# The weights of a ternary feed-forward go into their rounded tile by another DMA queue, and a raw copy is loaded for the test on them

**Profiler page.** The page is one execution under the profiler, slowest core; times in us unless marked ns, Lnnn a source line. Parts: engine busy times, 40 slices in busy tenths (PEclk is TensorE's granted clock), DMA queues, the critical chain, the costliest instruction groups (busy, mean ns, idle before and its releaser), DMA issues.

```text
span 111.7 us, 1812 instructions; the slowest of 8 cores (107.1 to 111.7 us)
## 1 busy us (share of the span) xinstructions
PE 100.0 (89%) x667; PEld 71.8 (64%) x667; DVE 80.9 (72%) x147; ACT 62.6 (56%) x74; POOL 39.4 (35%) x40
## 2 busy tenths in 40 slices
PE   4957699968799999999999999999999999999830
PEld 4724497736776656666666654578688888887720
DVE  2499349999999899894132308259999999995930
ACT  5000845896699898988888889522224242424000
POOL 8279069960510384371109801010970130000000
PEclk9996559999999999999999999999999999999995
DMA  2989700021214231223940000200000000000050
GB/s 67 169 232 310 236 28 0 23 70 45 58 47 104 57 74 29 70 50 82 321 119 1 0 6 0 70 24 0 0 0 6 0 0 0 0 0 0 6 185 21
DMA packets 3901, 7.01 MB, mean 63 GB/s; under 512 B 688, under 2 KB 1968, under 8 KB 3632
## 3 DMA queue, kind: packets, MB, share of 16 engines
q1 hardware_dynamic: 3888, 6.84, 22.6%
HBM read 4.22 MB, written 0.52 MB: 42 GB/s over the span
## 4 chain that ended last, share of the span: by engine, by line
PE 72%; DVE 11%; DMA 8%; ACT 2%; SPq 1%; issue 1%
PE ring L674 27%; PE ring L603 18%; PE pair L634 16%; DMA staged<-in_weights 8%; DVE hf L284 4%; PE pair L573 3%; DVE mid_lo L278 2%; PE misc L646 2%; PE ring L588 2%; PE misc L653 2%; DVE x_nat L269 1%; DVE queries_turned L261 1%; ACT w_hi L476 1%; PE pair L559 1%; PE misc L688 1%
## 5 line engine op out<-in xcount | busy, mean ns | idle before, releaser
L506 ACT ACTIVATE probs<-ring,shift 128x1024 f32<-128x1024 f32 x32 | 35.4, 1117 | 5.1 <-PE ring L603 2.1
L518 ACT ACTIVATE hf<-ring,small 128x512 f32<-128x512 f32 x16 | 11.0, 690 | 21.5 <-PE ring L674 21.5
L634 PE MATMUL pair<-probs,v_aug 128*32 128x256 f32 x256 | 20.2, 391 | 0.0
L603 PE MATMUL ring<-mid_hi,mid_lo 128*128 128x256 f32 x96 | 17.5, 305 | 0.1
L603 PEld LDWEIGHTS ring<-mid_hi,mid_lo 128*128 128x128 f32 x96 | 13.1, 191 | 6.8 <-issue 5.8
L174 POOL TENSOR_TENSOR staged<-staged,w_hi 128x2048 f32<-128x2048 f32 (+2 forms) x4 | 13.1, 3281 | 10.2 <-DVE w_hi L316 10.2
L329 DVE STREAM_TRANSPOSE o_tok<-pair 128x512 f32<-128x512 f32 x8 | 5.7, 715 | 14.9 <-PE pair L634 14.9
L182 POOL TENSOR_TENSOR o_nat<-o_tok,o_inv 128x128 f32<-128x128 f32 x8 | 4.3, 539 | 28.3 <-DVE o_inv L331 28.3
L674 PE MATMUL ring<-up_hi,w_hi 128*128 128x512 f32 x32 | 13.6, 425 | 0.0
L674 PE MATMUL ring<-mid_lo,w_hi 128*128 128x512 f32 x32 | 12.6, 395 | 0.0
L674 PE MATMUL ring<-mid_hi,w_hi 128*128 128x512 f32 x32 | 12.6, 394 | 0.0
(11 more groups left out here) (97 smaller groups left out, 170.1 us busy)
## 6 DMA issues: line engine op xcount, KB each, us to landing
staged<-in_weights SPq DMA_DIRECT2D x2, 1024.0 KB, 9.5
mid_hi<-queries_turned SPq DMA_DIRECT2D x24, 64.0 KB, 2.0
x_nat<-in_x SPq DMA_DIRECT2D x2, 256.0 KB, 3.5
staged<-in_weights SPq DMA_DIRECT2D x1, 512.0 KB, 9.3
y_sum<-in_xT SPq DMA_DIRECT2D x1, 512.0 KB, 12.7
mid_lo<-queries_turned SPq DMA_DIRECT2D x8, 64.0 KB, 2.0
small<-in_small SPq DMA_DIRECT2D x1, 281.0 KB, 7.1
staged<-in_weights SPq DMA_DIRECT2D x1, 256.0 KB, 2.8
```

What stands on the lines that cost most here:

```text
L506: nc.scalar.activation(probs[:, n % E_RING, half].rearrange("p g m -> p (g m)"), ring[:, 2 * half:2 * half + 2].rearrange("p g n -> p (g n)"),
L518: nc.scalar.activation(hf[:, n % 8], ring[:, n % 4], ACT.Gelu, scale=scales[:, (2 + layer) * KB + b:(2 + layer) * KB + b + 1]).then_inc(se ...
L603: last = nc.tensor.matmul(ring[:, g, c * POS:(c + 1) * POS], kt[:, s % K_RING, h, c * P:(c + 1) * P], q_spread[s % Q_RING][:, g, h * POS:( ...
L634: last = nc.tensor.matmul(out, v_aug[:, s % 2, h, c, g], probs[:, n % E_RING, g // 2, g % 2, c * POS:(c + 1) * POS], start=(c == 0), stop= ...
```

**Old kernel.**

| | us |
|---|---|
| time, median of 3 runs (range) | 113.13 (113.03 to 113.14) |
| the profiled execution: span of the slowest core (0) | 111.7 |
| spans of the other cores | 107.1 to 111.4 |
| chain that ended last: TensorE / VectorE / DMA / ScalarE | 72% / 11% / 8% / 2% |

**Computes.**

```python
xn = layernorm(x)                                    # x: (32, 256, 128) float32
q = xn @ wq.T + bq; heads = q.reshape(16, 32, 256, 8)  # keys and values are the queries
attn = softmax(heads @ heads.T / sqrt(128)) @ heads
a = attn.reshape(...) @ wu.T + bu
h = silu(xn @ w1.T * s1) * (xn @ w2.T * s2)          # 128 -> 512, weights are -1, 0 or 1
h = gelu(h @ h1.T * s3)                              # 512 -> 512
h = gelu(h @ h2.T * s4)                              # 512 -> 512
out = x + a + h @ w3.T * s5                          # 512 -> 128
```

**Patch.** Section 0 is loaded from DRAM straight into `w_hi` by GpSimd's DMA queue, once the first half of x has landed; sections 1 to 3 follow on that queue after GpSimd's squares. TensorE waits for these loads. The rounding on ScalarE and VectorE and the subtraction on GpSimd are gone. A raw copy of each section is loaded on SyncE's queue after the spreading of queries 0, 1, 2 and 3, and VectorE takes the largest absolute value of the low 16 bits of its words at s = 5, 6, 7 and in the second hidden layer. The general program reads the raw copy. `silu_out` becomes a part of `probs`, and `staged` becomes `raw`, which holds all sections.

```diff
 @block.sync
-            load_weights(0)
-            load_weights(1)
             sp.dma_start(y_sum[:], io["xT"]).then_inc(sem["xT_loaded"], 16)
             for s in range(SUBS):
                 spread_queries(s)
-                if s == SUBS - 2:
-                    load_weights(2)
-            load_weights(3)
+                if s < len(SECTIONS):
+                    load_raw(s)
 @block.gpsimd
+            def load_weights(n):
+                first, end = SECTIONS[n]
+                pool.dma_start(w_hi[:, first:end], io["weights"][:, first:end]).then_inc(sem[f"w_loaded{n}"], 16)
             pool.memset(mid_hi[:, 0].bitcast(F32), 0.0).then_inc(sem["spread_cleared"], 1)
+            pool.wait_ge(sem["x_loaded0"], 16)
+            load_weights(0)
             pool.wait_ge(sem["const_set"], 1)
...
             square_norms(0)
             square_norms(1)
-            weight_remainders(0)
+            load_weights(1)
+            load_weights(2)
+            load_weights(3)
             pool.wait_ge(sem["gated"], TILES * KB)
...
-                if s == SUBS - 4:
-                    weight_remainders(1)
-            weight_remainders(2)
-            weight_remainders(3)
 @block.vector
-            def round_weights(n): ...
-            def judge_remainders(n): ...
+            def judge_weights(n):
+                first, end = SECTIONS[n]
+                dve.wait_ge(sem[f"raw_loaded{n}"], 16)
+                low_halves = raw[:, first:end].bitcast(I16).rearrange("p (w two) -> p w two", two=2)[:, :, 0]
+                nc.vector.tensor_reduce(out=mem["low_bits"][:, n:n + 1], in_=low_halves, axis=AX.X, op=ALU.max, apply_absolute_value=True
+                                        ).then_inc(sem["weights_judged"], 1)
...
-                if s == 1:
-                    round_weights(1)
-                if s == 2:
-                    judge_remainders(0)
                 if s == SUB + 1:
                     features_out(0)
-                if s == SUBS - 1:
-                    judge_remainders(1)
+                if s >= SUBS - 3:
+                    judge_weights(s - SUBS + 3)
...
-                    round_weights(2)       # n == 8
-                    round_weights(3)       # n == 13
-                    judge_remainders(2)    # n == 17
-                    judge_remainders(3)    # n == 18
-                    worst_remainder()
+                    judge_weights(3)       # n == 17
+                    worst_low_bits()
 @block.scalar
-            round_up_weights()
             xn_whole(0)
 @block.tensor
-                    pe.wait_ge(sem["w_rounded"], layer + 2)
+                    pe.wait_ge(sem[f"w_loaded{layer + 1}"], 16)
```

More of the change, by code:

```diff
@@ L10 @@
 I32 = mybir.dt.int32
+I16 = mybir.dt.int16
 ACT = mybir.ActivationFunctionType
@@ L50 @@
 SECTIONS = (W1, H1), (H1, H2), (H2, W3), (W3, WCOLS)
-STAGE = KB * HID
 SCALES, BIAS_U = 0, 4 * KB + 1
@@ L75, in fast @@
     x_nat, xn_nat, xn_hi, xn_lo, xn_full = mem["x_nat"], mem["xn_nat"], mem["xn_hi"], mem["xn_lo"], mem["xn_full"]
-    staged, w_hi = mem["staged"], mem["w_hi"]
-    hf, silu_out = mem["hf"], mem["silu_out"]
+    raw, w_hi = mem["raw"], mem["w_hi"]
+    hf, silu_out = mem["hf"], mem["probs"][:, E_RING - 1].rearrange("p h g n -> p (h g) n")
     up_hi, up_lo, mid_hi, mid_lo = mem["up_hi"], mem["up_lo"], mem["mid_hi"], mem["mid_lo"]
@@ L94, in gate_slot @@
         return pair if k % GATE_SLOTS == 2 else ring[:, 2 * (k % GATE_SLOTS):2 * (k % GATE_SLOTS) + 2]
-    def section(n):
-        first, end = SECTIONS[n]
-        return staged[:, n % 2, 0:end - first], w_hi[:, first:end]
     with nc.Block() as block:
@@ L107, in _, with load_raw @@
             sp.dma_start(mem["small"][:], io["small"]).then_inc(sem["small_loaded"], 16)
-            def load_weights(n):
+            def load_raw(n):
                 first, end = SECTIONS[n]
-                if n >= 2:
-                    sp.wait_ge(sem["remainders_judged"], n - 1)
-                sp.dma_start(staged[:, n % 2, 0:end - first], io["weights"][:, first:end]).then_inc(sem[f"w_loaded{n}"], 16)
+                sp.dma_start(raw[:, first:end], io["weights"][:, first:end]).then_inc(sem[f"raw_loaded{n}"], 16)
             def spread_queries(s):
@@ L168, in square_norms @@
                     nc.gpsimd.tensor_tensor(to, heads[:, :, 0:half], heads[:, :, half:2 * half], ALU.add).then_inc(sem["squared"], 1)
[L171 to L174, removed]
             def normalise(s):
@@ L358, in split_low, with worst_low_bits @@
                 nc.vector.tensor_tensor(lo[:, u, b], hf[:, n % 8], hi[:, u, b].bitcast(F32), ALU.subtract).then_inc(sem["h_lo_done"], 1)
-            def worst_remainder():
-                dve.wait_ge(sem["remainders_judged"], len(SECTIONS))
-                nc.vector.tensor_reduce(out=mem["largest"][:, 1:2], in_=mem["remainders"][:], axis=AX.X, op=ALU.max).then_inc(sem["worst_ready"], 1)
+            def worst_low_bits():
+                dve.wait_ge(sem["weights_judged"], len(SECTIONS))
+                nc.vector.tensor_reduce(out=mem["largest"][:, 1:2], in_=mem["low_bits"][:], axis=AX.X, op=ALU.max).then_inc(sem["worst_ready"], 1)
             def raise_flag():
@@ L445, in _ @@
                     add_attention(0)
-                    round_weights(2)
                 if n == 11:
                     add_attention(1)
-                if n == 13:
-                    round_weights(3)
             for n in range(16, 24):
@@ L454, in _ @@
                 if n == 17:
-                    judge_remainders(2)
-                if n == 18:
-                    judge_remainders(3)
-                    worst_remainder()
+                    judge_weights(3)
+                    worst_low_bits()
                 if n == 21:
@@ L470, in load_table @@
                 nc.scalar.activation(mem["table_row"][:], mem["ones_row"][0:1, 0:1], function).then_inc(sem["tables_loaded"], 1)
[L473 to L476, removed]
             def xn_high(u):
@@ L682, in down @@
                 if n == 0:
-                    pe.wait_ge(sem["w_rounded"], 4)
+                    pe.wait_ge(sem["w_loaded3"], 16)
                     pe.wait_ge(sem["o_turned"], SUBS)
@@ L699, in _ @@
             q_product(1)
-            pe.wait_ge(sem["w_rounded"], 1)
+            pe.wait_ge(sem["w_loaded0"], 16)
             for k in range(TILES * KB):
@@ L752, in general_programs @@
     xn, scales, y_sum = mem["xn_full"], mem["scales"], mem["y_sum"]
-    up_weights = mem["x_nat"][:].rearrange("p u s e -> p (u s e)")
-    hidden_weights = mem["staged"][:].rearrange("p n w -> p (n w)")
-    down_weights = mem["xn_nat"][:, 0].rearrange("p s e -> p (s e)")
+    raw = mem["raw"]
     hidden_a = mem["hf"][:].rearrange("p (u b) t -> p u b t", u=TILES)
     hidden_b = mem["probs"][:, 0:TILES].rearrange("p u i j t -> p u (i j) t")
-    gate_out = mem["silu_out"][:, 0]
+    gate_out = mem["probs"][:, E_RING - 1, 0, 0]
     heads, values = mem["queries_turned"][:, 0].rearrange("p (h n) -> p h n", h=HALVES), mem["v_aug"][:, 0, 0, :, 0]
@@ L779, in sync @@
         with sp.If(flag != 0):
-            for to, first, end in ((up_weights, W1, H1), (hidden_weights, H1, W3), (down_weights, W3, WCOLS)):
-                sp.dma_start(to, io["weights"][:, first:end]).then_inc(s_("weights_loaded"), 16)
             sp.dma_start(y_sum[:], io["xT"]).then_inc(s_("xT_loaded"), 16)
@@ L790, in gpsimd @@
         with pool.If(flag != 0):
-            pool.wait_ge(s_("weights_loaded"), 16 * 3)
             pool.memset(values, 1.0).then_inc(s_("ones_set"), 1)
@@ L800, in up @@
             for half, at in enumerate((W1, W2)):
-                last = nc.tensor.matmul(ring[:, half], up_weights[:, at + b * P:at + (b + 1) * P], xn[:, u], start=True, stop=True)
+                last = nc.tensor.matmul(ring[:, half], raw[:, at + b * P:at + (b + 1) * P], xn[:, u], start=True, stop=True)
             last.then_inc(s_("up_done"), 1)
@@ L809, in hidden @@
                 pe.wait_ge(s_("gelu_done"), n)
-            h, at = ((hidden_a, 0), (hidden_b, H2 - H1))[layer]
+            h, at = ((hidden_a, H1), (hidden_b, H2))[layer]
             for i in range(KB):
-                last = nc.tensor.matmul(ring[:, 0], hidden_weights[:, at + i * HID + b * P:at + i * HID + (b + 1) * P], h[:, u, i],
+                last = nc.tensor.matmul(ring[:, 0], raw[:, at + i * HID + b * P:at + i * HID + (b + 1) * P], h[:, u, i],
                                         start=(i == 0), stop=(i == KB - 1))
@@ L819, in down @@
             for i in range(KB):
-                last = nc.tensor.matmul(pair[:, u], down_weights[:, i * P:(i + 1) * P], hidden_a[:, u, i], start=(i == 0), stop=(i == KB - 1))
+                last = nc.tensor.matmul(pair[:, u], raw[:, W3 + i * P:W3 + (i + 1) * P], hidden_a[:, u, i], start=(i == 0), stop=(i == KB - 1))
             last.then_inc(s_("down_done"), 1)
@@ L867, in tensor @@
         with pe.If(flag != 0):
-            pe.wait_ge(s_("weights_loaded"), 48)
```

(10 more changed lines are left out.)

**Predicted.** Behind 29 us ScalarE's exponentials, then TensorE's matmuls were taken to set the pace, so only the head gains: 0.7 + 1.0 + 0.9 = 2.6 us, less 0.3 us, giving 113.1 - 2.3 = 110.8 us, range 108.3 to 113.4 us.

**Outcome.** Slower: a run takes 6.6% more time than it did.

The changed kernel takes 121.24 us (120.11 to 121.86) against 113.13 us, a ratio of 1.066 with a 95% interval of 1.057 to 1.075. By the medians it is 8.1 us slower; the forecast was 110.8 us. Now and then an execution falls in a slower state, in which some cores show a lower clock, and the ratios and their intervals leave such runs out.

A forecast was written before the change was run, and what follows sets the result against it.

The forecast's parts named there:

- gains in the head: Before the scores: earlier query product 0.7 us, its faster clock 1.0 us, quicker cast of the keys 0.9 us; sum 2.6 us.
- 0.3 us for everything the new transfers might do: Deduction for GpSimd's first load issue and 5 MB of loads between 20 and 40 us sharing engines with small query transfers.
- The way to the other side: Raw copies ahead of queries 1 to 4 in one queue, scores waiting, later normalisation: 114.5 us; slower given 0.14.
- Nothing gained behind 29 us from less work on VectorE and GpSimd: Behind 29 us ScalarE, then TensorE set the pace; removed roundings, subtractions and cheaper judging lie off the chain, worth nothing.
- 0.7 us because ScalarE no longer rounds ahead of the copies: In the head, the query product can begin once the second transposes are done, without section 0's rounding: 0.7 us gained.
- 0.9 us from the cast of the keys: VectorE's cast took 2.07 us beside GpSimd's subtraction, 0.4 us elsewhere; without the subtraction, 0.9 of 1.66 us counted.
- 1.0 us from the clock in the query product: Earlier `small` shrinks TensorE's gap, so core 0's 3.46 us product nears 2.01 us; 1.0 of up to 1.45 us counted.
- The issue of the first load ahead of the power on GpSimd: In the head, this issue precedes the power the normalisation waits for; a cost within the 0.3 us taken off.

**Why the prediction was wrong.**

The prediction summed gains in the head and took off 0.3 us for everything the new transfers might do. That last term is the step that failed. The main cause of the measured 8.1 us (121.24 us for 113.13 us) is that 5 MB of weights and raw copies were loaded from 21 to about 47 us, the stretch in which 64 KB transfers spread the queries for the scores. Before, such a transfer landed in 2.0 us (median, 4.5 us at most); beside the loads it took up to 11.7 us. VectorE waited for them for 11.0 us, which it never did before, and the first scores, for which TensorE was free at 26.4 us, started at 30.5 us.

- **The size of the term.** With the same bytes loaded later (both kinds of load from about 50 us on, and the three large raw copies judged only in the first hidden layer) the kernel took 112.4 us beside 113.9 us for the kernel before. The changed kernel stood 8.1 us above, this one 1.5 us below. By these medians the place of the loads, with the judging that follows it, is worth about 9.6 us, where I had written 0.3 us; that the loss is gone is clear, while the 1.5 us are inside the scatter of the kernel before (112.4 to 114.4 us). The mistake was to see three traffics that "share the engines" and to price a share. In these runs a small transfer lost more than that: it landed when much of the large traffic issued about the same time had gone through. By an estimate, 2.25 MB at the 300 GB/s of this stretch are about 7.5 us, and beside them alone the delayed query transfers took 5.1 to 11.3 us.
- **The way to the other side.** The prediction named the raw copies ahead of the queries in one queue, with 114.5 us. It had the right waits, but not the main culprit, and its loss of 1.4 us is a sixth of the measured one. With the raw copies moved behind all queries the kernel still took 118.6 us; with them on GpSimd's queue instead, in the same stretch, it stood at 1.08 times the kernel before, so their place in the queries' queue wasn't the main cause. Moving GpSimd's weights away and leaving the raw copies gave 115.9 us. So each traffic hurts by itself (5.4 and 2.8 us above the kernel before), the early weights most.
- **In which grain the engines mix them.** In the changed kernel the four transfers of query piece 0 were issued at 19.9, 20.5, 21.1 and 21.8 us and took 2.0, 2.0, 5.9 and 8.6 us: the last two went beside sections of 1 MB, the first of which landed in 7.4 us. The Trainium skill (DMA: Bandwidth & Descriptors, "Queues, rings and completion order") says that an engine alternates between its queues only after a whole packet of descriptors. The last two were issued 0.6 us apart and landed 3.4 us apart, which would fit that. But where the loads began only after piece 0 had landed, the four transfers of piece 2 took 8.3 to 8.8 us each and landed as close together as they were issued. No run here looked into a single engine, so where in the transfers' way the delay arises stays open, and only the delay is shown.
- **The clock fell as well.** While the scores waited, TensorE's granted clock fell: its mean from 30 to 40 us was 0.71 (1.00 before), and four score matmuls took 1.19 us at first and 0.73 us later. How much of the loss that is wasn't measured apart; the prediction had no term for it.
- **Nothing gained behind 29 us from less work on VectorE and GpSimd.** Right: VectorE lost 8.4 us of busy time, GpSimd 11.8 us, and the last 96 matmuls of the hidden layers took 22.32 us for 22.31 us. With the loads late, the way from the ready shift of the scores to the end took 82.5 us (median of the cores) for 82.4 us before.
- **0.7 us because ScalarE no longer rounds ahead of the copies.** Right in size: the query product of the slowest core began at 12.67 us where it had begun at 13.28 us.
- **0.9 us from the cast of the keys.** Right in its cause and too careful for that core: the cast took 0.41 us for 2.07 us. In the kernel before, the two cores on which it ended before GpSimd's subtraction began took 0.41 us too, the six others 1.19 to 2.44 us. The three issues of loads on GpSimd (1.72 us) didn't slow it.
- **1.0 us from the clock in the query product.** This didn't come. The small constants landed a little sooner on the slowest core (7.95 us for 8.92 us), but TensorE still stood idle for 2.2 us until the second half was normalised, and the product took 3.22 us at a mean granted clock of 0.59 of full speed (it takes 2.01 us at 1.00). In the changed kernel 2 of 8 cores ran it in 2.01 us, before also 2. Nor does an early `small` make it fast: in the kernel before, the core that had it first (7.17 us) needed 3.45 us. So the 2.6 us that the prediction added up for the head nearly came, 2.5 us on the slowest core, but partly by luck: the cast gave 1.7 us for 0.9 us, and the product got only 0.2 us shorter where 1.0 us was counted.
- **The issue of the first load ahead of the power on GpSimd.** Harmless: it took 0.72 us, ended 0.64 us before the variance was ready, and section 0 landed 5.6 us after its issue, in time.

**What to carry to other kernels.**

Before a load is moved, list the small transfers on the critical path in the stretch where it will land: a 64 KB transfer that took 2 us alone mostly took 5 to 12 us beside 2 to 5 MB, and neither another queue nor a few us of delay helped. Price such a load by its bytes over the rate of the stretch, from its issue on, and ask which wait ends inside that time. When the loads are moved on, look at who consumes them too: an engine that works in order and reaches the consumer too early turns the saved wait into another one (8.4 us for the raw copies here).

**What the runs showed of the hardware.**

- Four transfers of 64 KB, each 2.0 us without the loads, took 5.1 to 9.5 us on SyncE's queue, with nothing else in it, while GpSimd's queue moved 2.25 MB: separate queues gave no protection.
- Waiting for one small piece and then starting the loads only passed the delay to the next one: the two transfers of piece 1 that left just after the loads' start took 9.6 and 11.3 us, where they took 2.0 to 2.1 us with the loads late.
- With 2.25 MB and 2.75 MB under way together, a raw copy of 1 MB took 15.6 us to land; with the other traffic gone (raw copies late alone) it took 7.9 us.
- The largest absolute value of every second 16-bit element of 2,048 words took 2.23 to 2.29 us, the same as the reduction of 2,048 float32 words before (2.23 to 2.28 us).
